# Gated linear scan layer on 8 Trainium2 cores: the projections of 14 of 16 column blocks as 2x2 block products with seven multiplications, and the residual made in the second half

### What is the reference?

```python
n = layernorm(x)
xn = rmsnorm(n)
out_gate = silu(xn @ Wga.T) * (xn @ Wgb.T)
f = sigmoid(xn @ Wf.T + bf)
z = (xn @ Wz.T) * sigmoid(xn @ Wzg.T)
h_t = f_t * h_(t-1) + z_t                  # scan over the 2048 tokens, bf16 inputs
x = x + (out_gate * h) @ Wout.T + bout + n # n is the residual inside the layer
m = layernorm(x)
# top 2 of 32 experts by m @ Wr.T; softmax weights g
x = x + (sum over experts of g * (m @ U) @ V) * (0.9 + 0.2 * gate)
```

### What was edited?

For 14 of the 16 column blocks (7 pairs `M`) the product of a weight pair with `xn` is taken as a product of 2x2 blocks: 2 column blocks by 2 feature halves of the weights, and 2 feature halves by 2 token tiles of `xn`. Seven multiplications of 8 matmuls each replace eight (Strassen's scheme in Winograd's form). A fast group (M, projection, token half h) is thus 56 matmuls for four results, and there are 70 of them. Two sets of three banks (`bA`, `bB`, `bC`) take turns. ScalarE copies three partial sums out of PSUM as float32, VectorE adds to each what PSUM holds of another bank, and the fourth result stays in `bA`. GpSimd makes four sums of the weights for each pair and projection, in three ring slots; the sums of `xn` are made once, half by GpSimd, half by VectorE. The first block pair is computed as before. The residual is no longer made and stored in the first half: the tail reads `x` again, ScalarE scales and shifts it, and GpSimd adds the bias of the output. Wout, U and V are cast to bf16 copies in HBM while the projections run, and the tail loads those. A new x tile is loaded as soon as the old one in its buffer is normalised; before, its `xr` store had to be over. Below is the core of the diff.

```diff
+def fast_order():
+
+    order = [(M, pr, h) for M in range(1, MS // 2 - 1) for pr in range(NPR) for h in (0, 1)]
+    M = MS // 2 - 1
+    order += [(M, pr, h) for pr in (FF, ZG, ZZ) for h in (0, 1)]
+    return order + [(M, pr, h) for h in (0, 1) for pr in (GA, GB)]
+def quads(M, h):
+
+    return [(2 * M, 2 * h), (2 * M + 1, 2 * h + 1), (2 * M, 2 * h + 1), (2 * M + 1, 2 * h)]
 
...
+    def half(t, k2):
+        return xn[:, (t * 2 + k2) * 4096:(t * 2 + k2 + 1) * 4096]
+
+    B11 = [half(2 * h, 0) for h in (0, 1)]
+    B21 = [half(2 * h, 1) for h in (0, 1)]
+    B12 = [half(2 * h + 1, 0) for h in (0, 1)]
+    B22 = [half(2 * h + 1, 1) for h in (0, 1)]
+    T1, T2, T4N = [[tsum[:, (3 * h + i) * 4096:(3 * h + i + 1) * 4096] for h in (0, 1)] for i in range(3)]
+    moving = {P1: B11, P2: B21, P3: B22, P4: T4N, P5: T1, P6: T2, P7: B12}
+
+    A11, A12, A21, A22, S1, S2, S4 = range(7)
+    fixed = {P1: A11, P2: A12, P3: S4, P4: A22, P5: S1, P6: S2, P7: A21}
+
+    def wpart(slot, i):
+        return ring[:, slot * UNIT + i * 1024: slot * UNIT + (i + 1) * 1024]
...
+    fh, sz, sga = tiles(0), tiles(8), tiles(16)
+    gts = [mid[:, (24 + i) * 512:(25 + i) * 512] for i in range(4)]
+    part = [[tmp32[:, (3 * s + i) * 512:(3 * s + i + 1) * 512] for i in range(3)] for s in (0, 1)]
+    banks = [(4, 5, 6), (0, 1, 2)]
...
             def load_x(c):
                 i = c % XSTAGE
                 if c >= XSTAGE:
-                    e.wait_ge(s_xr[i], 16 * (c // XSTAGE))
+                    wait_normalised(e, c - XSTAGE)
                 e.dma_start(out=xst[i], in_=x_h[c * 128:(c + 1) * 128, :]).then_inc(l_xst[i], 16)
...
+            for m, t in gated_order[:-4 * 2]:
+                store_gated(m, t)
...
+            load_wo(0)
             load_X(0)
-            store_gated(MS - 1, 0)
+            for m, t in gated_order[-8:-4]:
+                store_gated(m, t)
             load_gt(0)
-            for t in range(1, NT):
-                store_gated(MS - 1, t)
-            e.wait_ge(p_proj, NG)
-            for c in range(1, 4):
-                load_X(c)
-            load_gt(1)
+            load_wo(1)
+            e.wait_ge(p_prod, unit_end[(last, GA)])
+            load_X(1)
+            e.wait_ge(p_prod, 7 * NW)
+            load_X(2)
+            load_X(3)
+            for m, t in gated_order[-4:]:
+                store_gated(m, t)
+            load_wo(2)
+            load_wo(3)
             load_X(4)
             load_X(5)
+            e.wait_ge(l_ub, 16)
+            e.dma_start(out=u_sb, in_=ub_h[:, :]).then_inc(l_u, 16)
+            e.wait_ge(d_gated, len(gated_order))
+            load_gt(1)
+            wait_result_read(e, NW - 1, 3)
+            e.wait_ge(l_vb, 16)
+            e.dma_start(out=v_sb, in_=vb_h[:, :]).then_inc(l_v, 16)
             e.wait_ge(p_w, 16)
             load_gt(2)
             for c in range(NC):
...
-            def residual(c):
-
-                x = xst[c % XSTAGE]
-                e.wait_ge(d_q, chain_at(c))
-                e.wait_ge(a_xn if c % 2 else d_xn, c // 2 + 1)
-                e.tensor_scalar(x, x, pp[:, c:c + 1], qq[:, 2 * c:2 * c + 1], ALU.mult, ALU.add).then_inc(g_half, 1)
-                e.wait_ge(g_half, c + 1)
-                if c == 0:
-                    e.wait_ge(l_bout, 16)
-                e.tensor_tensor(x, x, bout, ALU.add).then_inc(g_xr, 1)
+            def load_unit(u):
+                M, pr = units[u]
+                s = u % SLOTS
+                if u >= SLOTS:
+                    e.wait_ge(p_prod, unit_end[units[u - SLOTS]])
+                else:
+                    b = min((s + 1) * UNIT // 2048, NB - 1)
+                    e.wait_ge(p_proj, grp_at[(b // NPR, b % NPR, NT - 1)])
+                for j in (0, 1):
+                    row = ((2 * M + j) * NPR + pr) * 128
+                    e.dma_start(out=ring[:, s * UNIT + j * 2048:s * UNIT + (j + 1) * 2048],
+                                in_=wp_h[row:row + 128, :]).then_inc(l_w[s], 16)
+
+            def weight_sums(u):
+                s = u % SLOTS
+                e.wait_ge(l_w[s], 32 * (u // SLOTS + 1))
+                e.tensor_tensor(wpart(s, S1), wpart(s, A21), wpart(s, A22), ALU.add).then_inc(g_wsum, 1)
+                e.wait_ge(g_wsum, 4 * u + 1)
+                e.tensor_tensor(wpart(s, S2), wpart(s, S1), wpart(s, A11), ALU.subtract).then_inc(g_wsum, 1)
+                e.tensor_tensor(wpart(s, A21), wpart(s, A11), wpart(s, A21), ALU.subtract).then_inc(g_wsum, 1)
+                e.wait_ge(g_wsum, 4 * u + 2)
+                e.tensor_tensor(wpart(s, S4), wpart(s, A12), wpart(s, S2), ALU.subtract).then_inc(g_wsum, 1)
 
             e.dma_start(out=idbf[:], in_=id_h[:, :]).then_inc(l_id, 16)
-            load_w(0)
+            load_w0(0)
...
+
+
+            e.wait_ge(a_ev1, 8)
+            e.wait_ge(d_ev1, 8)
+            wait_normalised(e, 10)
+            e.tensor_tensor(T1[0], B12[0], B11[0], ALU.subtract).then_inc(g_tsum, 1)
+            wait_normalised(e, 11)
+            e.wait_ge(g_tsum, 1)
+            e.tensor_tensor(T2[0], B22[0], T1[0], ALU.subtract).then_inc(g_tsum, 1)
+            e.wait_ge(p_proj, grp_at[(1, GB, 1)])
+            e.tensor_tensor(B12[0], B22[0], B12[0], ALU.subtract).then_inc(g_tsum, 1)
+            e.wait_ge(g_tsum, 2)
+            wait_normalised(e, 15)
+            e.tensor_tensor(T4N[0], B21[0], T2[0], ALU.subtract).then_inc(g_tsum, 1)
+
+            for u in range(SLOTS):
+                load_unit(u)
+            for u in range(len(units)):
+                weight_sums(u)
+                if u >= 1 and u + 2 < len(units):
+                    load_unit(u + 2)
+                if 1 <= u < 1 + ND:
+                    for j in range(4):
+                        w = slice(j * 4 * 512, (j + 1) * 4 * 512)
+                        e.dma_start(out=wob_h[(u - 1) * 128:u * 128, w], in_=wo_h[(u - 1) * 128:u * 128, w]).then_inc(l_wob, 16)
+                elif u == 1 + ND:
+                    e.dma_start(out=ub_h[:, :], in_=u_h[:, :]).then_inc(l_ub, 16)
+                    e.dma_start(out=vb_h[:, :], in_=v_h[:, :]).then_inc(l_vb, 16)
+            e.wait_ge(l_bout, 16)
...
             for c in range(NC):
+                e.wait_ge(a_res, c + 1)
+                e.tensor_tensor(X[c % XSLOT], X[c % XSLOT], bout, ALU.add).then_inc(g_res, 1)
...
+            e.matmul(ps[7][:, 0:NE], wab[:, :], attrt[:, :], start=True, stop=True).then_inc(p_aw, 1)
+
+            def product(w, p, bank, first):
+                M, pr, h = FAST[w]
+                s = unit_at[(M, pr)] % SLOTS
+                for k in range(8):
+                    mm = e.matmul(ps[bank][:, :], wpart(s, fixed[p])[:, k * 128:(k + 1) * 128],
+                                  moving[p][h][:, k * 512:(k + 1) * 512], start=(first and k == 0), stop=(k == 7), skip_group_check=not first)
+                mm.then_inc(p_prod, 1)
+
+            for w, (M, pr, h) in enumerate(FAST):
+                u = unit_at[(M, pr)]
+                bA, bB, bC = banks[w % 2]
+                if w >= 2:
+                    wait_result_read(e, w - 2, 4)
+                elif w == 1:
+                    for g in GROUPS[-4:]:
+                        wait_group_read(e, g)
+                e.wait_ge(l_w[u % SLOTS], 32 * (u // SLOTS + 1))
+                product(w, P1, bA, True)
+                if w >= 2:
+                    e.wait_ge(d_add, 3 * (w - 2) + 1)
+                product(w, P2, bB, True)
+                if h == 0:
+                    e.wait_ge(g_wsum, 4 * u + 2)
+                if w == 0:
+                    e.wait_ge(g_tsum, 4)
+                elif w == 1:
+                    e.wait_ge(d_tsum, 4)
+                e.wait_ge(a_copy, 3 * w + 1)
+                product(w, P6, bA, False)
+                if w >= 2:
+                    e.wait_ge(d_add, 3 * (w - 2) + 3)
+                product(w, P5, bC, True)
+                if h == 0:
+                    e.wait_ge(g_wsum, 4 * u + 3)
+                e.wait_ge(a_copy, 3 * w + 2)
+                product(w, P7, bA, False)
+                if h == 0:
+                    e.wait_ge(g_wsum, 4 * u + 4)
+                e.wait_ge(a_copy, 3 * w + 3)
+                product(w, P3, bC, False)
+                e.wait_ge(d_add, 3 * w + 2)
+                product(w, P4, bA, False)
+
             r = 0
             for kind, c, n in STEPS:
+                bank = ps[wbanks[r % WB]]
                 if kind == "W":
                     t = c // 4
                     e.wait_ge(l_gt[t % 2], 16 * (t // 2 + 1))
                     e.wait_ge(l_wo[n], 64)
-                    if r >= WBANKS:
...
+                group(1, ZG, t)
                 if more:
                     scaled_out(c + 2)
-                group(1, ZG, t)
+                group(1, GA, t)
                 if more:
                     scaled_out(c + 3)
-            for m, pr, t in act_groups:
-                if m >= 2:
-                    group(m, pr, t)
+
```

(177 more changed lines are left out.)

270 lines of the change are left out of this document (121 added, 149 removed).

### What does the profiler show before the change?

The page is one execution under the profiler, slowest core; times in us unless marked ns, Lnnn a source line. Parts: engine busy times, 40 slices in busy tenths (PEclk is TensorE's granted clock), DMA queues, the critical chain, the costliest instruction groups (busy, mean ns, idle before and its releaser), DMA issues.

```text
span 1574.2 us, 19872 instructions; the slowest of 8 cores (1567.5 to 1574.2 us)
## 1 busy us (share of the span) xinstructions
PE 1493.4 (95%) x7490; PEld 695.6 (44%) x7490; DVE 513.0 (33%) x1080; ACT 306.4 (19%) x527; POOL 170.9 (11%) x142
## 2 busy tenths in 40 slices
PE   2589999999999999999999999999997999999996
PEld 1244444444444444444444444444443454444443
DVE  5288710312202021220202122020311565555554
ACT  3155521111111111111111111111120121111111
POOL 3477710000000000000000000000001000000000
PEclk9889999999999999999999999999999999999998
DMA  9976292626252222222222222220417423432111
GB/s 243 216 221 242 93 167 41 107 44 104 46 93 50 41 54 44 50 47 36 53 40 54 44 51 42 40 54 1 97 61 166 132 108 138 153 122 81 72 54 80
DMA packets 34892, 140.92 MB, mean 90 GB/s; under 512 B 4336, under 2 KB 12656, under 8 KB 25968
## 3 DMA queue, kind: packets, MB, share of 16 engines
q0 software_dynamic: 15264, 54.70, 21.3%
q1 hardware_dynamic: 19536, 84.96, 15.2%
HBM read 152.39 MB, written 41.94 MB: 123 GB/s over the span
## 4 chain that ended last, share of the span: by engine, by line
PE 88%; DMA 5%; DVE 3%; issue 1%; POOL 1%; ACT 0%; SPq 0%; DVEq 0%; ACTq 0%; POOLq 0%
PE ps L372 66%; PE ps L389 13%; PE ps L417 4%; PE ps L433 3%; DMA xr<-wo 2%; DMA wo<-x 2%; DMA xn<-xr 2%; DVE bst L563 1%; PE ps L400 1%; PE ps L350 1%; PE ps L410 0%; DVE mid L608 0%; POOL wo L308 0%; DVE wo L584 0%; POOL ring L292 0%
## 5 line engine op out<-in xcount | busy, mean ns | idle before, releaser
L372 PE MATMUL ps<-xn,ring 128*128 128x512 bf16 x5120 | 1110.9, 380 | 4.3 <-ACT awb L494 4.3
L372 PEld LDWEIGHTS ps<-xn,ring 128*128 128x128 bf16 x5120 | 501.4, 98 | 608.3 <-issue 9.5
L606 DVE TENSOR_TENSOR mid<-ps,mid 128x512 bf16<-128x512 f32 x64 | 44.2, 691 | 485.4 <-PE ps L372 485.4
L602 DVE TENSOR_TENSOR mid<-mid,ps 128x512 bf16<-128x512 bf16 x64 | 44.0, 687 | 327.7 <-PE ps L372 327.7
L292 POOL DMA_DIRECT2D ring<-wp x80 | 43.3, 543 | 832.9 <-PE ps L372 810.4
L389 PE MATMUL ps<-wo,gt 128*128 128x512 bf16 x384 | 88.2, 389 | 10.3 <-DVE xn L669 9.1
L608 DVE TENSOR_TENSOR_SCAN mid<-mid,S 128x512 bf16<-128x512 bf16 x64 | 90.0, 1407 | 6.6
L389 PE MATMUL ps<-wo,xn 128*128 128x512 bf16 x384 | 86.0, 379 | 0.0
L475 ACT ACT_TABLE_LOAD x25 | 32.1, 1283 | 268.6 <-PE ps L372 268.5
L480 ACT ACT_TABLE_LOAD x25 | 32.1, 1283 | 264.2 <-PE ps L372 264.2
L482 ACT ACTIVATE mid<-ps 128x512 bf16<-128x512 f32 x64 | 38.3, 598 | 163.9 <-PE ps L372 163.9
(11 more groups left out here) (91 smaller groups left out, 659.2 us busy)
## 6 DMA issues: line engine op xcount, KB each, us to landing
ring<-wp POOLq DMA_DIRECT2D x80, 512.0 KB, 5.4
wo<-x SPq DMA_DIRECT2D x12, 1024.0 KB, 7.7
xr<-wo SPq DMA_DIRECT2D x12, 1024.0 KB, 7.8
xn<-xr SPq DMA_DIRECT2D x11, 1024.0 KB, 5.1
out<-xn SPq DMA_DIRECT2D x11, 1024.0 KB, 4.3
gt<-gts SPq DMA_DIRECT2D x64, 128.0 KB, 1.9
wo<-wo POOLq DMA_DIRECT2D x12, 512.0 KB, 14.8
gt<-x SPq DMA_DIRECT2D x4, 1024.0 KB, 16.0
```

The lines of the kernel that those rows point to most:

```text
L372: mm = e.matmul(ps[q % 4][:, :], ring[:, at:at + 128], xn[:, (t * KD + k) * 512:(t * KD + k + 1) * 512], start=(k == 0), stop=(k == KD - 1))
L602: e.tensor_tensor(og[t], sga[t], ps[q % 4][:, :], ALU.mult).then_inc(d_grp, 1)
L606: e.tensor_tensor(sz[t], ps[q % 4][:, :], sz[t], ALU.mult).then_inc(d_grp, 1)
```

### How fast was the old version?

| | us |
|---|---|
| time, median of 3 runs | 1576.34 (1575.48 to 1845.79) |
| the profiled execution's own time | 1576.08 |
| its span in the trace (slowest core) | 1574.2 |
| TensorE busy with matmuls | 1493.4 (95%) |
| VectorE busy | 513.0 (33%) |
| ScalarE busy | 306.4 (19%) |
| GpSimd busy | 170.9 (11%) |
| chain that ended last: projection matmuls (L372) | 66% of the span |
| chain that ended last: output projection matmuls (L389) | 13% of the span |

### What was expected?

The prediction took TensorE to bound the projections and summed, in us, 1576.3 - 120.7 (matmuls) + 5 (stalls) + 2 (first unit) - 12 (start) + 6 (tail) = 1456.6; it predicted 1457 us, range 1432 to 1492.

### What happened to the run time?

The edit saved 6.2% of the run time.

The kernel takes 1478.86 us (median of 4 executions, 1477.97 to 1482.14) against 1576.34 us before: the ratio is 0.9379, 95% interval 0.9354 to 0.9404, so 97.5 us less. Executions in which the cores of one die ran at a lower granted clock are left out of every number here; of the run without the weight sums (the last experiment) one execution remains.

A forecast was written before the change was run, and what follows sets the result against it.

The forecast's parts named there:

- 560 matmuls of 0.2155 us are 120.7 us: In the 14 changed blocks, seven eighths of 4480 matmuls remain; 560 go, saving 120.7 us on the path setting the end.
- 7 us of stalls: In the changed blocks: 5 us for stalls where VectorE is held up, and 2 us the first unit may wait.
- VectorE and ScalarE fit behind the products: Per fast group of 12.07 us: largest loads 7.7 us VectorE, 4.8 us ScalarE; each copy or addition hides behind one product.
- such a hold-up: In the changed blocks, VectorE held up, as a bf16 product beside a GpSimd addition was (4.38 us): 5 us added.
- GpSimd's sums take an estimated 2.3 us each: Weight sums in the changed blocks: four per unit take 9.3 us against 24.1 us of matmuls, so they fit.
- The strongest rival: GpSimd's bf16 sums take 7 us each beside VectorE; 35 units last 28 us each, ending near 1593 us; slower chance 0.03.
- 12 us off the start: At the start, transposes wait 23.4 us, largely because x tiles wait for the residual's stores; removing those takes back 12 us.
- 6 us on the tail: In the tail, ScalarE and GpSimd make the residual; collisions with VectorE and loads at the change of stage cost 6 us.

### Why was the prediction right?

The forecast of 1457 us with a range of 1432 to 1492 held, and so did its reason: the changed blocks are bound by the count of matmuls. But of the 120.7 us that the missing matmuls promised over a fifth was lost, not the 7 us that the forecast allowed. The main cause of the outcome is the 560 matmuls that go. With the staging, the buffers and the second-half residual of the new kernel but plain products, the kernel took 1569.7 us against 1576.3 before; only the seven products bring 1478.9. In the 14 blocks they are worth 94.0 us (966.9 with plain products, 872.9 with seven).

- *560 matmuls of 0.2155 us are 120.7 us, less 7 us of stalls.* The count was right (the run with plain products gives 966.9 us for 4480 matmuls, 0.2158 us each, which makes 120.9 us and changes nothing) and the stalls were too small: 26.7 us are lost. Spreading the casts of Wout, U and V out gave back 11.0 us, leaving out GpSimd's weight sums 8.9 us; the two removed different waits. The remaining 6.8 us, by this sum, were not isolated.
- *VectorE and ScalarE fit behind the products.* Right in the outcome: copies of 0.595 and additions of 0.686 us, and only five waits of TensorE on VectorE's additions, 2.1 us together. The largest load was too small, though: the forecast had 7.7 us of VectorE in a group of 12.07 us, and by the page's means a group with four products and four gated products takes about 9.6 us (three additions of 0.686, three products of 1.098 and one of 0.68, four gated products of 0.895). Without GpSimd's weight sums VectorE was busy 86 us less in the 14 blocks with as many instructions, so it stands still that long beside them. The forecast had foreseen such a hold-up and priced it at 5 us; most of it hides behind the products.
- *A queue of stores was not in the sum.* While casts of Wout, U and V issued in a row were under way, the 128 KB stores of the gated product took 20.5 us in the median, their four buffers were not enough, and the wait travelled through VectorE and ScalarE to TensorE: 9.9 us idle, and matmuls at a lower granted clock after it (0.64 in the next 5 us).
- *GpSimd's sums take an estimated 2.3 us each, 9.3 us per unit (one pair of column blocks and one projection) of 24.1 us.* Right: 2.18 to 2.48 us. The strongest rival, 7 us each and a GpSimd-bound kernel near 1593 us, is refuted by these durations. The Trainium skill gives about 2.6 cycles per element for a two-input GpSimd operation (page "GPSIMD Engine Reference", section "Elementwise — side-by-side cycle accounting"); an estimate from that page's figure and its 1.2 GHz is 2.2 us for 1024 elements, and the trace agrees.
- *12 us off the start, because x loads no longer wait for the residual's stores.* The mechanism was right, the size too small: 21.9 us. TensorE's wait before the transposes of the second token tile fell from 18.4 to 1.8 us. With those stores put back and GpSimd's residual operations still away it was 16.9 us, and the second tile began 13.5 of the 19.1 us later again that it had gained. That run as a whole took 1513.1 us, 34 us more, but part of this is made by waits that the experiment added, so the stores' share in the whole start is not settled.
- *6 us on the tail.* This term was three times too small: 19.5 us. The forecast named collisions with VectorE and the new loads, and put 6 us on both together. With the GpSimd additions left out the tail is 23.7 us shorter; with additions of the same shape that nobody waits for it is only 9.6 us shorter. So most of the tail's loss comes with small VectorE operations (32 numbers or 1 per partition) on TensorE's path, standing still for up to 4.5 us beside an addition; the rest, at most 9.6 us, is by subtraction the wait for the addition's result.

By stretch, the blocks are 95.5 us shorter where 113.7 were forecast, the tail 19.5 us longer where 6 were, and the start 21.9 us shorter where 12 were: two misses of 18 and 13.5 us and one of 10 us the other way leave the sum 22 us low. That the third went the other way was luck: without it the forecast would have been 32 us low.

### What carries over to other kernels?

A scheme that removes an eighth of the matmuls paid 94.0 of 120.7 us here, where each copy and addition has a product's time to hide behind and the operands' sums are made ahead; count the gain by steps of the matmul, then look for what the new helpers stop. The price of a GpSimd operation is not the time it keeps GpSimd busy, but the time for which it can hold up a VectorE operation that TensorE waits for, here up to 4.5 us for 0.3 us of work: put it where VectorE's chain to TensorE is not waiting, or give the work to another engine. ScalarE's scalings of the same blocks cost nothing that shows; the bias on ScalarE was not tried. Large casts between HBM buffers are better spread in small slices when short stores with few buffers share the DMA engines: here that gave 11.0 us.

### What did the runs show of the hardware?

- VectorE operations of 0.15 to 0.30 us that started beside a GpSimd addition ended with it: 4.50 us beside 4.49, 3.67 beside 3.60, 5.62 with the end of one of 7.92. An addition with one input in PSUM was untouched, 0.69 us beside 4.51.
- A store of 128 KB, 2.7 us in the median, took 20.5 us in the median while four casts of Wout of 512 KB and two of U and V of 2048 KB were under way, and 3.3 us beside two of 512 KB; four loads of projection weights ran in either stretch.
- After a wait of TensorE of 5.5 us the granted clock stood at 0.50 (1.2 GHz) for the next 6 us and more, so a wait cost more than its idle time; the whole tail ran at 0.95 with 31.1 us of waits, and at 0.98 before with 17.3.
